# Routed experts' first-layer weights held in SBUF, and attention scores joined in batches of 16, prepared several chunks ahead

### Which function is being tuned?

```python
def reference(x, src, dst, edge_weight, ...):
    ...
    x = x + gnn0(layernorm(x))            # support[src] * edge_weight, summed by dst
    x = x + ffn0(layernorm(x))            # two ternary layers, 1024 -> 512 -> 1024
    x = x + attention(layernorm(x))       # graph attention, below
    x = x + moe(layernorm(x))             # shared expert + routed experts, below

# attention: N, IN_FEAT, OUT_FEAT, HEADS, E = (2500, 1024, 256, 4, 40000)
z = jnp.einsum('ni,hif->nhf', h, W)
el = jnp.einsum('nhf,hf->nh', z, a_l)
er = jnp.einsum('nhf,hf->nh', z, a_r)
e = jax.nn.leaky_relu(el[src] + er[dst], NEG_SLOPE)
m = jax.ops.segment_max(e, dst, num_segments=N)
ex = jnp.exp(e - m[dst])
s = jax.ops.segment_sum(ex, dst, num_segments=N)
alpha = ex / s[dst]
out = jax.ops.segment_sum(alpha[:, :, None] * z[src], dst, num_segments=N)

# routed experts: 8 experts, 2 per token, 1024 -> 256 -> 1024
h1 = jax.nn.gelu(jnp.einsum('td,edh->teh', flat, rw1) + rb1[None], approximate=False)
expert_out = jnp.einsum('teh,ehd->ted', h1, rw2) + rb2[None]
mixed = jnp.einsum('ted,te->td', expert_out, weights)
return (shared_out + mixed).reshape(b, s, d)
```

### What does the change do?

In the attention stage the batch is 16 chunks in place of 32, and the last 16 chunks are two batches of 8. VectorE splits a batch's scores 7 chunks ahead of its first use, TensorE turns them 5 ahead, and ScalarE copies the rows 4 ahead, where all three stood directly before the first use. Ahead of the first chunk 80 projection matmuls are done in place of 160.

In the expert stage the first-layer weights of all 8 experts (8 MB) are loaded once, during routing, into the room that `x_all` leaves free, and each turn reads its expert's part from there at an address in a register. The split parts of both layers have one buffer in place of two and are made by halves, in the turn in which they are used; the raw second layer has two buffers in place of one. The gathered token rows move into a tile that is free by then.

```diff
-BATCH = 32
-NB = NE // BATCH
+BATCH = 16
+BATCHES = (BATCH,) * (NE // BATCH - 1) + (BATCH // 2, BATCH // 2)
+NB = len(BATCHES)
+BATCH_AT = tuple(sum(BATCHES[:b]) for b in range(NB))
+BATCH_OF = tuple(b for b in range(NB) for _ in range(BATCHES[b]))
+SPLIT_BEFORE = {max(0, at - 7): b for b, at in enumerate(BATCH_AT)}
+TURN_BEFORE = {max(0, at - 5): b for b, at in enumerate(BATCH_AT)}
+COPY_BEFORE = {max(0, at - 4): b for b, at in enumerate(BATCH_AT)}
 PRODUCTS = 6 * KD
-Z_FIRST = 160
+Z_FIRST = 80
...
 def attention_turns():
 
     left = NT * PRODUCTS - Z_FIRST
-    spread = NE - BATCH // 2
+    spread = NE - BATCHES[-1]
...
-                ).then_inc(el_in[n // BATCH], 16)
+                ).then_inc(el_in[BATCH_OF[n]], 16)
...
             def mask_chunk(n):
-                b = n // BATCH
-                if n % BATCH == 0:
+                b = BATCH_OF[n]
+                if n == BATCH_AT[b]:
                     pe.wait_ge(rows_ready, b + 1)
                 pe.wait_ge(apart_ready, n + 1)
                 at_least(pe, taken, n - 2)
                 t.matmul(masked[:, n % 3, :], apart[:, n % 8, :], never[:].rearrange("p h n -> p (h n)"),
                          start=True, stop=False)
-                t.matmul(masked[:, n % 3, :], pick[:, n % BATCH:n % BATCH + 1].to_broadcast([P, P]), el_rows[:, b % 2, :], start=False, stop=True).then_inc(masked_ready, 1)
+                t.matmul(masked[:, n % 3, :], pick[:, n - BATCH_AT[b]:n - BATCH_AT[b] + 1].to_broadcast([P, P]), el_rows[:, b % 2, :], start=False, stop=True).then_inc(masked_ready, 1)
...
-                    if n % BATCH == 0:
-                        turn_rows(n // BATCH)
+                    if n in TURN_BEFORE:
+                        turn_rows(TURN_BEFORE[n])
                     mask_chunk(n)
...
             def rows(b):
                 act.wait_ge(rows_turned, b + 1)
-                at_least(act, masked_ready, BATCH * (b - 1))
+                at_least(act, masked_ready, BATCH_AT[b - 1] if b else 0)
                 s.copy(el_rows[0:2 * BATCH, b % 2, :], row_bank[0:2 * BATCH, :]).then_inc(rows_ready, 1)
...
-                    if n % BATCH == 0:
-                        rows(n // BATCH)
+                    if n in COPY_BEFORE:
+                        rows(COPY_BEFORE[n])
...
             def parts(b):
-                dve.wait_ge(el_in[b], 16 * BATCH)
+                size = BATCHES[b]
+                dve.wait_ge(el_in[b], 16 * size)
                 at_least(dve, rows_turned, b - 1)
-                edges = g.edge_el[:, b * BATCH:(b + 1) * BATCH, :]
+                chunks = slice(BATCH_AT[b], BATCH_AT[b] + size)
...
+                st.link(v.tensor_copy(el_parts[:, b % 2, :, 0, 0:size], whole))
+                v.tensor_tensor(el_parts[:, b % 2, :, 1, 0:size], whole, el_parts[:, b % 2, :, 0, 0:size].bitcast(F32),
                                 ALU.subtract).then_inc(parts_ready, 1)
...
-                    if n % BATCH == 0:
-                        parts(n // BATCH)
+                    if n in SPLIT_BEFORE:
+                        parts(SPLIT_BEFORE[n])
                     take(n)
...
+        @block.sync
+        def _(sp):
+            for e in range(EXPERTS):
+                sp.dma_start(g.raw1_all[:, e * KD * EH:(e + 1) * KD * EH].rearrange("p (c f) -> p c f", c=KD),
+                             g.rw1[e].rearrange("(p c) f -> p c f", p=P)).then_inc(g.raw1_in, 16)
...
-        raw1, raw2 = sb("raw1", [P, KD * EH]), sb("raw2", [P, 2 * D])
-        w1_hi, w1_lo = sb("w1_hi", [P, 2, KD, EH], F32R), sb("w1_lo", [P, 2, KD, EH], F32R)
-        w2_hi, w2_lo = sb("w2_hi", [P, 2, 2, D], F32R), sb("w2_lo", [P, 2, 2, D], F32R)
+        raw2 = sb("raw2", [P, 2, 2 * D])
+        w1_hi, w1_lo = sb("w1_hi", [P, KD, EH], F32R), sb("w1_lo", [P, KD, EH], F32R)
+        w2_hi, w2_lo = sb("w2_hi", [P, 2, D], F32R), sb("w2_lo", [P, 2, D], F32R)
         all_bias1, bias1, all_bias2 = sb("all_bias1", [P, EXPERTS * 2]), sb("bias1", [P, 2, 2]), sb("all_bias2", [P, EXPERTS * D])
-        rows = sb("rows", [P, 2, GT, D])
+        rows = g.shared[:].rearrange("p (k q d) -> p k q d", k=2, q=GT)
...
+        PART = KD // 2
...
-                at_least(sp, m.raw1_used, i)
-                sp.dma_start(raw1[:].rearrange("p (c f) -> p c f", c=KD),
-                             g.rw1.rearrange("e (p c) f -> p e c f", p=P)[:, bass.ds(e, 1), :, :].rearrange("p e c f -> p (e c) f")).then_inc(m.raw1_in, 16)
-                at_least(sp, m.raw2_used, i)
-                sp.dma_start(raw2[:].rearrange("p (m n) -> p m n", m=2),
-                             g.rw2.rearrange("e (m p) n -> p (e m) n", p=P)[:, bass.ds(e * 2, 2), :]).then_inc(m.raw2_in, 16)
+                at_least(sp, m.w2_low, 2 * (i - 1))
+                sp.dma_start(raw2[:, i % 2, :].rearrange("p (m n) -> p m n", m=2),
+                             g.rw2.rearrange("e (m p) n -> p (e m) n", p=P)[:, bass.ds(e * 2, 2), :]).then_inc(raw2_in[i % 2], 16)
...
                     if it:
-                        k = it.i % 2
-                        pe.wait_ge(m.raw2_used, it.i + 1)
+                        pe.wait_ge(m.w2_low, 2 * (it.i + 1))
                         at_least(pe, m.y_kept, it.i * GT + q - 1)
-                        output(it.i, k, q)
+                        output(it.i, q)
...
                 if it:
-                    k = it.i % 2
                     pe.wait_ge(m.lo_ready, (it.i + 1) * GT)
-                    pe.wait_ge(m.raw1_used, it.i + 1)
+                    pe.wait_ge(m.w1_low, 2 * (it.i + 1))
...
+            def first_high(i, e, part):
+                at_least(act, m.hidden_ready, 2 * i)
+                s.copy(w1_hi[:, part * PART:(part + 1) * PART, :].rearrange("p c f -> p (c f)"),
+                       g.raw1_all[:, bass.ds(e * KD * EH + part * PART * EH, PART * EH)]).then_inc(m.w1_high, 1)
+
+            def token_high(i, q):
+                act.wait_ge(m.turned_ready, i * GT + q + 1)
+                at_least(act, m.hidden_ready, 2 * i)
+                s.copy(hi[:, :, q * P:(q + 1) * P],
+                       turned[:].rearrange("p h (c n) -> p (h c) n", n=P)).then_inc(m.hi_ready, 1)
+
+            def scaled(i, q):
+                n = i * GT + q
+                act.wait_ge(m.y_kept, n + 1)
+                s.activation(y_out[:, i % 2, q, :], y_out[:, i % 2, q, :], ACT.Copy,
+                             scale=g.sorted_prob[:, n:n + 1]).then_inc(m.y_scaled, 1)
+
+            def second_high(i, c):
+                act.wait_ge(raw2_in[i % 2], (i // 2 + 1) * 16)
+                at_least(act, m.y_ready, i * GT)
+                s.copy(w2_hi[:, c, :], raw2[:, i % 2, c * D:(c + 1) * D]).then_inc(m.w2_high, 1)
+
             def body(item):
...
+                it, old = item(1), item(2)
                 if it:
-                    for q in range(GT):
-                        n = it.i * GT + q
-                        act.wait_ge(m.y_kept, n + 1)
-                        s.activation(y_out[:, it.i % 2, q, :], y_out[:, it.i % 2, q, :], ACT.Copy,
-                                     scale=g.sorted_prob[:, n:n + 1]).then_inc(m.y_scaled, 1)
-                it = item(1)
+                    e = act.value_load(g.expert[0:1, it.i:it.i + 1], min_val=0, max_val=EXPERTS - 1)
+                    if it.i == 0:
+                        act.wait_ge(g.raw1_in, 16 * EXPERTS)
+                    token_high(it.i, 0)
+                    first_high(it.i, e, 0)
+                    first_high(it.i, e, 1)
+                    token_high(it.i, 1)
+                    second_high(it.i, 0)
+                if old:
+                    scaled(old.i, 0)
+                if it:
+                    second_high(it.i, 1)
+                if old:
+                    scaled(old.i, 1)
...
+            def first_low(i, e, part):
+                dve.wait_ge(m.w1_high, 2 * i + part + 1)
+                split_vector(v, w1_lo[:, part * PART:(part + 1) * PART, :].rearrange("p c f -> p (c f)"),
+                             g.raw1_all[:, bass.ds(e * KD * EH + part * PART * EH, PART * EH)],
+                             w1_hi[:, part * PART:(part + 1) * PART, :].rearrange("p c f -> p (c f)"), m.w1_low)
...
+            def second_low(i, c):
+                dve.wait_ge(raw2_in[i % 2], (i // 2 + 1) * 16)
+                dve.wait_ge(m.w2_high, 2 * i + c + 1)
+                split_vector(v, w2_lo[:, c, :], raw2[:, i % 2, c * D:(c + 1) * D], w2_hi[:, c, :], m.w2_low)
...
+                it, old = item(1), item(2)
                 if it:
                     e = dve.value_load(g.expert[0:1, it.i:it.i + 1], min_val=0, max_val=EXPERTS - 1)
...
                     if it.i == 0:
+                        dve.wait_ge(g.raw1_in, 16 * EXPERTS)
+                    low(it.i, 0)
+                    first_low(it.i, e, 0)
+                    first_low(it.i, e, 1)
+                    low(it.i, 1)
+                if old:
```

(55 more changed lines are left out.)

### What did one profiled run look like?

The page is one execution under the profiler, slowest core; times in us unless marked ns, Lnnn a source line. Parts: engine busy times, 40 slices in busy tenths (PEclk is TensorE's granted clock), DMA queues, the critical chain, the costliest instruction groups (busy, mean ns, idle before and its releaser), DMA issues. The chain is left out here.

```text
span 3095.9 us, 49283 instructions
## 1 busy us (share of the span) xinstructions
PE 2722.5 (88%) x13341; PEld 2147.1 (69%) x13341; DVE 2433.0 (79%) x5201; ACT 1644.5 (53%) x3229; POOL 1658.8 (54%) x1473
## 2 busy tenths in 40 slices
PE   4999969999997997998888899999997794599997
PEld 3788734444444775776676688888887683588886
DVE  8557759999997677477777899999999776477775
ACT  3555633333334535333333699999997450366664
POOL 1788846666664480777775355555553330143443
PEclk9999989999998998999999999999999896699998
DMA  5333489999993022111111588889888540699997
GB/s 186 109 100 102 126 296 352 352 347 352 351 346 111 1 109 84 30 23 23 23 23 22 184 309 305 307 308 305 305 309 258 189 179 24 238 291 299 285 284 180
DMA packets 200348, 621.25 MB, mean 201 GB/s; under 512 B 43084, under 2 KB 52675, under 8 KB 196495
## 3 DMA queue, kind: packets, MB, share of 16 engines
q0 software_dynamic: 135040, 429.23, 42.9%
q1 hardware_dynamic: 65166, 190.26, 17.7%
HBM read 534.22 MB, written 84.95 MB: 200 GB/s over the span
## 5 line engine op out<-in xcount | busy, mean ns | idle before, releaser
L652 POOL DMA_INDIRECT g_rows<-z_rows,edge_src x704 | 712.4, 1012 | 539.5 <-PE g_totals L1513 228.1
L1475 PE MATMUL g_sums<-g_rows,g_share 128*128 128x256 f32 x1760 | 446.0, 389 | 2.4 <-ACT g_share L1452 2.2
L1100 POOL DMA_INDIRECT shared<-el_rows,edge_src x352 | 336.4, 956 | 180.2 <-issue 107.0
L693 ACT ACTIVATE g_scaled_hi<-g_rows,edge_weight_sorted 128x1024 fp32r<-128x1024 f32 x176 | 202.6, 1151 | 353.5 <-DMA g_rows<-z_rows,edge_src 350.2
L707 PE MATMUL g_sums<-g_rows,g_share 128*128 128x512 f32 x704 | 333.3, 596 | 23.9 <-DMA g_rows<-z_rows,edge_src 23.9
L1475 PEld LDWEIGHTS g_sums<-g_rows,g_share 128*128 128x128 f32 x1760 | 308.9, 191 | 36.5 <-ACT g_share L1452 3.8
L324 POOL DMA_INDIRECT edge_list<-payload,row_i x196 | 260.8, 1330 | 124.4 <-issue 116.5
L1341 DVE TENSOR_REDUCE t_largest<-t_masked 128x4 f32<-128x512 f32 x352 | 231.6, 685 | 57.6 <-PE t_masked L1186 51.0
L728 DVE SCALAR_TENSOR_TENSOR g_scaled_lo<-g_rows,edge_weight_sorted,g_scaled_hi 128x1024 fp32r<-128x1024 f32 x176 | 225.7, 1282 | 44.2 <-ACT g_scaled_hi L693 40.9
L2155 POOL DMA_INDIRECT out_dram<-e_y_out,sorted_token x56 | 115.3, 2058 | 243.2 <-ACT e_y_out L2234 205.2
L1448 ACT ACTIVATE g_scaled_hi<-g_rows,g_factor 128x256 fp32r<-128x256 f32 x528 | 228.1, 495 | 14.7 <-DMA g_rows<-z_rows,edge_src 13.1
(11 more groups left out here) (403 smaller groups left out, 7420.6 us busy)
## 6 DMA issues: line engine op xcount, KB each, us to landing
e_raw<-in_L_ffn_rw_dram SPq DMA_DIRECT2D x56, 1024.0 KB, 7.4
g_rows<-z_rows,edge_src POOLq DMA_INDIRECT x704, 5.8
g_place_of<-place_rows SPq DMA_DIRECT2D x44, 256.0 KB
z_rows<-z_zout SPq DMA_DIRECT2D x20, 512.0 KB, 3.0
x_rows<-x_all SPq DMA_DIRECT2D x20, 512.0 KB, 2.6
z_rows<-t_zout SPq DMA_DIRECT2D x20, 512.0 KB, 2.6
s_x<-x_rows SPq DMA_DIRECT2D x20, 512.0 KB, 6.9
xn_rows<-s_rows SPq DMA_DIRECT2D x10, 1024.0 KB, 4.3
```

The lines of the kernel that those rows point to most:

```text
L652: pool.indirect_dma_start(out=r.rows[:, slot, :], out_offset=None, in_=table, in_offset=bass.IndirectOffsetOnAxis(ap=g.src[:, i * GT + q:i ...
L1100: q.indirect_dma_start(out=g.edge_el[:, n, :], out_offset=None, in_=g.el, in_offset=bass.IndirectOffsetOnAxis(ap=g.src[:, n:n + 1], axis=0 ...
L1475: t.matmul(sums[:, it.buf(2), h // 2, h % 2 * HF:(h % 2 + 1) * HF], share[:, it.buf(2), n, :], r.rows[:, it.buf(4) * GT + q, h * HF:(h + 1 ...
```

### How fast was the old version?

| | |
|---|---|
| median of 3 runs | 3094.99 us (3087.47 to 3096.17) |
| profiled execution's own time | 3097.73 us |
| span of the profile | 3095.9 us |
| PE, DVE, ACT, POOL busy over the span | 88%, 79%, 53%, 54% |
| attention, 1450 to 1500 us: PE, DVE, POOL busy | 45.69, 35.98, 37.83 us of 50 |
| routing, 2600 to 2620 us: PE, DVE busy | 1.06, 18.35 us of 20 |
| the same 20 us: share of the DMA engines | 0.00 |
| experts, 2700 to 2800 us: PE, DVE, ACT, POOL busy | 95.90, 74.68, 62.15, 41.91 us of 100 |
| the same 100 us: share of the DMA engines | 0.99 at 294 GB/s |

### Did it help?

Faster: a run takes 2.0% less time than it did.

The kernel takes 3031.98 us (median of 8 runs, 3026.57 to 3036.47) against 3094.87 us before (8 runs, 3087.47 to 3101.69). The ratio is 0.9796 with a 95% interval of 0.9782 to 0.981: 63 us, or 2.0%, less. The profiled execution took 3029.39 us.

A forecast was written before the change was run, and what follows sets the result against it. It took GpSimd's gathers and the tail behind them to bound attention, and the DMA engines the experts, with TensorE next. 3095 - 30 (attention) - 34 (turns) - 4 (prefetch, sooner start) = 3027 us, range 3000 to 3060.

The forecast's parts named there:

- the shorter turns: Expert stage: a turn falls from 14.6 to 13.4 us, set by TensorE; 28 turns times 1.2 us are 34 us.
- the start of the expert stage: Expert stage: prefetch falls where DMA engines are idle and the first turn starts a few microseconds sooner; 4 us.
- The DMA engines no longer set the expert turn: Expert stage: two queues fill 98%, weights 41.4%; half of that goes, leaving 77% or 11.3 us a turn.
- Attention: Attention stage: only 15 chunks left after the last gather, last take near 1698 us, 33 us less; counted as 30.
- The other side: Expert stage: single-buffered splits in series with TensorE, 17.5 us a turn, experts lose 81 us, 3142 us; slower 0.02.

### Why was the prediction right, and which of its steps missed?

The forecast was 3027 us within 3000 to 3060; 3031.98 us were measured. The direction, the range and the main mechanism held, but two terms of the sum were off in opposite directions, 10 us too much for the shorter turns and 12 us too little for the start of the expert stage. That the sum came within 5 us is luck.

**Main cause.** Two things make the kernel faster by 63 us: the expert stage, in which the DMA engines no longer lengthen the turns (24.4 us in the traces) and the first turn no longer waits for the next turn's load (16 us), and attention, in which the scores are joined in smaller batches that are prepared ahead and stop TensorE less (28 us). Together these make 69 us, because the two profiled executions lie 69 us apart and not 63.

**The DMA engines no longer set the expert turn.** The prediction read from the DMA view that weights, token gathers and additions filled the 16 engines, and that without the first-layer loads TensorE would set the turn, the time in which one group of 256 tokens goes through its expert. That is shown from both sides. With the 1 MB load per turn put back into the new kernel, read by nothing, the turn went from 13.66 to 14.33 us (14.57 before) and the time to 3053.65 us; TensorE then waited 17.4 us in all for token gathers from 2640 to 3000 us, and without that load it doesn't wait for them there. With that load left out of the old kernel, order and buffers unchanged, the time fell to 3060.28 us and 26 of the 27 turns to 13.2 us, in which TensorE is never idle. So the 14.57 us were an average and not the pace of every turn: single turns of the kernel before took from 13.2 us, as fast as TensorE can, to 18.7 us. The Trainium skill, in "Trainium Kernel Development and Optimization", section Key Constraints, says that transfers issued from SyncE, ScalarE and GpSimd all run on the same 16 DMA engines; for SyncE and GpSimd the trace agrees, as their two queues together took 99.9% of the engines with the load put back and 85.8% without it.

**The turn was sized 0.26 us too short.** The prediction allowed 13.4 us: 12.9 us of TensorE and 0.5 us for the single-buffered splits, so 34 us over 28 turns. The turn is 13.66 us and the gain 24.4 us. TensorE alone needs 13.2 us: 5.75 for the hidden products, twice 2.9 for the outputs, twice 0.81 for the transposes. The single buffers cost nothing that the trace shows: from 2640 to 2990 us no product waits for a weight split. The rest is a new wait: ScalarE and VectorE each read the expert's number into a register ahead of their first token work, ScalarE's copy comes some 0.6 us later for it, and TensorE waits for VectorE before it can reuse the transposes' tile. With both reads moved behind the first token work the turn took 13.24 us on average, TensorE was never idle from 2700 to 2900 us, and the kernel took 3022.88 us.

**The start was sized 12 us too short.** The prediction gave 4 us for a sooner first turn. From the first transpose to the first hidden product it fell from 25.2 to 9.2 us, 16 us. In the old program order ScalarE had to copy the second turn's weights before the first turn's second half of tokens, and stood 15.31 us for that load. With the old order, and the first-layer weights loaded in the first turn only, the stretch was 12.8 us; but there the first turn took 22.4 us, because ScalarE then stood 10.23 us for the second turn's second-layer weights. The wait of 15.31 us stood in the trace of before, and the averages over the steady part of the stage don't show it. The prefetch itself cost nothing that shows: from the last chunk of attention to the first transpose it is 915.7 us, and it was 917.1.

**Attention: nearly the right size, incomplete reason.** The prediction gave 30 us and 28.2 us came. It counted the chunks left after the last gather, 15 at 1.2 us, which with the landing and the split makes 22 us from the last gather to the last chunk. It is 26.7 us, from two misses that partly cancel: VectorE begins the last split at 1689.8 us, 13 us after the last gather was issued at 1676.6 us, because it is still busy with chunks before it, and the 15 chunks then take 13.5 us, 0.9 each. And the tail isn't the whole reason. Counted from the first gather of the stage, the last chunk came after 498.0 us before and after 468.7 us now. With batches of 16 prepared directly before use it came after 560.1 us, 62 us later than before, and with batches of 32 prepared ahead after 481.2 us, 17 us earlier than before. Only both together give 468.7 us: preparing ahead takes the split, turn and copy off TensorE's path, and against batches of 32 prepared ahead, the small batch halves the waits for late gathers (TensorE's waits for the splits, from 1300 to 1700 us, are 13.3 us in place of 27.4) and leaves fewer chunks for the end. Of the last 12.5 us, 7.4 lie behind the last split, where 15 chunks are left in place of 23, and 5.1 ahead of it. The number of projection matmuls ahead of the first chunk went with the batch (80 with 16, 160 with 32); what it does alone was not run.

**The other side did not come.** The prediction's way to a slower kernel was that the single buffers would put ScalarE, VectorE and TensorE in series at 17.5 us a turn. They don't: the turn is 13.66 us, and from 2680 to 2780 us TensorE is busy for 98.60 of 100 us with VectorE at 80.06 and ScalarE at 65.21.

With the attention part of the change alone the kernel took 3067.1 us, 31.6 us less than the kernel before beside it, so by the medians each stage gives about half of the 63 us. The expert part alone was not run; the traces put it at 40 us.

### What carries over to other kernels?

When two queues together fill the DMA engines, look for data that is loaded again in every turn and for a stage in which those engines are idle: 8 MB loaded once during routing replaced 28 MB in the stage that was full. Look at the first turn of a pipelined stage by itself, since one instruction that waits for the next turn's load in an in-order engine can cost more than many turns save. A batch that several engines prepare one after the other must be prepared ahead of its use, and must be small enough that its data has arrived by then; here preparing ahead alone gave 17 of 29 us, and small batches alone lost 62 us.

### What did the runs show of the hardware that was not expected?

A wait of TensorE can cost more than its length. From 1300 to 1700 us the granted clock was 0.98 of full speed after the change, 0.95 before, and 0.91 with the small batches prepared directly before use. In the last of these, after a wait of 4.22 us for the split, matmuls of 512 columns started 0.43 us apart at a granted clock of 0.50, the level of 1.2 GHz, until about 1449 us, and then 0.23 us apart at 1.00, the level of 2.4 GHz. The Trainium skill, in "TensorE: Matmul & The Clock Gate", section "HAM oscillation — how this bites in real kernels", describes waits for data that let the clock fall, so that the work behind each of them starts at half rate; the trace agrees, with 0.43 against 0.23 us.

A register read ahead of a short instruction was not free here. In the turn shown, ScalarE's token copy began 1.73 us after the start of the transposes with the read in front of it, and 1.09 us after with the read behind it, though the read itself appears as no busy time. Steady turns took 13.6 us with the reads in front and 13.2 us with them behind.
